# Front work ahead of a recurrent chain's first key product, and other PSUM banks for the gate chunks of the last two attention steps

## The edit

In the front part: VectorE starts block 3's gates and sums the router's parts ahead of the key convolution of block 2, runs the gate series ahead of the query convolution, the scans ahead of the value convolution, and the router here instead of within step 2. ScalarE takes the exponentials of the rates ahead of the 64-row copy, and the router's exponentials here. TensorE projects v1 of block 1 here instead of within step 2, between the 64-row joining and the turning of the rates; the router's sum goes to another bank and no longer waits for all rates; the wait for the copied rows moves from the first key product to the first query product. In the last two attention steps the gate chunks use WORK_B, WORK_B, WORK_A, WORK_A, the waits follow, and ScalarE copies U before the SiLU of v1.

```diff
-        Z_BANK = (WORK_B, WORK_A, WORK_B, WORK_A)
+        Z_BANK, Z_BANK_END = (WORK_B, WORK_A, WORK_B, WORK_A), (WORK_B, WORK_B, WORK_A, WORK_A)
...
+        def z_bank(b, c):
+            return (Z_BANK if is_block(b + 2) else Z_BANK_END)[c][:, 0:REP * HD]
...
             def score_sums():
                 pe.wait_ge(S_["score_parts"], 1)
-                pe.wait_ge(S_["exp_sum"], 3 * NSB)
-                pe.matmul(bank[7][:, 448:448 + EXPERTS], C["ones"], score_part[:, :], start=True, stop=True).then_inc(S_["scores_sum"], 1)
+                pe.matmul(bank[K_BANK][:, 0:EXPERTS], C["ones"], score_part[:, :], start=True, stop=True).then_inc(S_["scores_sum"], 1)
...  project_z
-                elif c == 1:
+                elif c == 1 and is_block(st + 1):
                     pe.wait_ge(S_["conv_v1"], CONV * st)
                 elif c == 2 and is_block(st + 1):
                     pe.wait_ge(S_["conv_k"], CONV * (st + 2))
-                elif c == 2:
-                    pe.wait_ge(S_["z_gate"], CPS * b + 1)
                 elif is_block(st + 1):
                     pe.wait_ge(S_["conv_q"], CONV * (st + 2))
+                elif c == 2:
+                    pe.wait_ge(S_["conv_v1"], CONV * st)
                 else:
-                    pe.wait_ge(S_["z_gate"], CPS * b + 2)
+                    pe.wait_ge(S_["z_gate"], CPS * b + c)
...  turn_v
-                    pe.wait_ge(S_["z_gate"], CPS * b + 3)
+                    pe.wait_ge(S_["z_gate"], CPS * b + (3 if is_block(st + 1) else 2))
...  chain_keys
                 if n == 0:
-                    pe.wait_ge(S_["rows"], NSB)
-                elif n == 2:
                     pe.wait_ge(S_["router_steps"], 1)
...
                 pe.wait_ge(S_["qd"], n + 1)
+                if n == 0:
+                    pe.wait_ge(S_["rows"], NSB)
+                elif n == 2:
+                    pe.wait_ge(S_["exp_sum"], 3 * NSB)
...  attention_step, TensorE
-                if turned:
+                if turned and st > 2:
                     project_v1(st)
...  the front, TensorE
             turn_k(1)
+            score_sums()
             project_v0(1)
             join_y32(0)
             project_z(1, 3)
             join_z32(0)
+            gate_sums(3)
             pair_matrices(1, 0)
             join_y64(0)
-            gate_sums(3)
+            project_v1(2)
             turn_rates(3)
-            score_sums()
...  ScalarE: rates(p) is cut into growth_rates(p), which ends with gate_sum(p, 0), rate_rows(p) and the other two gate sums
...  attention_step, ScalarE
-                if st == 2:
-                    routes()
-                if turned:
+                if turned and ahead:
                     silu(st - 1, "v1")
                 if chain:
                     chain_U(st - 2, 1)
+                if turned and not ahead:
+                    silu(st - 1, "v1")
...  the front, ScalarE
             put_z32(0)
+            growth_rates(3)
             put_y64(0)
-            rates(3)
+            gate_sum(3, 1)
+            gate_sum(3, 2)
+            rate_rows(3)
+            routes()
...  attention_step, VectorE
-                if st == 2:
-                    router()
...  the front, VectorE
-            convolve(2, "k")
             gate_start(3)
             score_parts()
+            convolve(2, "k")
             diagonal(0)
             decayed_query(0)
+            gate_series(3)
             convolve(2, "q")
-            gate_series(3)
-            convolve(1, "v0")
             for c in range(CPS):
                 scan(2, c)
             zero_state(0)
+            convolve(1, "v0")
+            router()
```

More of the change, by code:

```diff
@@ L445, in project_z @@
                     pe.wait_ge(S_["conv_k"], CONV * (st + 2))
-                elif c == 2:
-                    pe.wait_ge(S_["z_gate"], CPS * b + 1)
                 elif is_block(st + 1):
                     pe.wait_ge(S_["conv_q"], CONV * (st + 2))
+                elif c == 2:
+                    pe.wait_ge(S_["conv_v1"], CONV * st)
                 else:
-                    pe.wait_ge(S_["z_gate"], CPS * b + 2)
+                    pe.wait_ge(S_["z_gate"], CPS * b + c)
                 t = slice(sb * SB + c * P, sb * SB + (c + 1) * P)
                 for k in range(ND):
-                    i = split3(pe, Z_BANK[c][:, 0:REP * HD], xn_hi[:, k, t], xn_lo[:, k, t], w_hi["z"][:, k, :], w_lo["z"][:, k, :], k == 0, k == ND - 1)
+                    i = split3(pe, z_bank(b, c), xn_hi[:, k, t], xn_lo[:, k, t], w_hi["z"][:, k, :], w_lo["z"][:, k, :], k == 0, k == ND - 1)
                 i.then_inc(S_["z_proj"], 1)
@@ L832, in gate_sum, with growth_rates @@
                 act.activation(dst[:, gate_cols(p)], gate_bank(n), ACT.Exp).then_inc(S_["exp_sum"], 1)
-            def rates(p):
-                low, at = slice(0, CPS * HEADS), 2 * (p % 2)
+            def growth_rates(p):
                 act.wait_ge(S_["softplus"], p + 1)
@@ L838, in rates, with rate_rows @@
                 gate_sum(p, 0)
+            def rate_rows(p):
+                low, at = slice(0, CPS * HEADS), 2 * (p % 2)
                 act.wait_ge(S_["rows_turned"], p + 1)
@@ L844, in rates @@
                 act.copy(rows[low, at, 0:1], C["zero"][low, 0:1]).then_inc(S_["rows_zero"], 1)
+            def rates(p):
+                growth_rates(p)
+                rate_rows(p)
                 gate_sum(p, 1)
@@ L898, in put_z @@
                     act.wait_ge(S_["og"], 2 * (b - 2) + c // 2 + 1)
-                act.activation(z_gate[:, b % 2, c, :], Z_BANK[c][:, 0:REP * HD], ACT.Silu).then_inc(S_["z_gate"], 1)
+                act.activation(z_gate[:, b % 2, c, :], z_bank(b, c), ACT.Silu).then_inc(S_["z_gate"], 1)
             def squares_q(st):
@@ L1312, in router @@
                 dve.wait_ge(S_["scores_sum"], 1)
-                router_step(dve.tensor_copy(scores[:, :], bank[7][:, 448:448 + EXPERTS]))
+                router_step(dve.tensor_copy(scores[:, :], bank[K_BANK][:, 0:EXPERTS]))
                 router_step(dve.max(best[:, :], scores[:, :]))
```

## The computation

```python
xn = layernorm(x)
q, k, v = split(silu(causal_conv(xn @ W_qkv, conv_w)))     # 4 taps
z = xn @ W_z
beta, g = sigmoid(xn @ W_b), -exp(A_log) * softplus(xn @ W_a + dt_bias)
# per token, with q and k normalised:
S = S * exp(g)
v_adj = (v - k @ S) * beta
S = S + outer(k, v_adj)
o = q @ S
o = rmsnorm(o) * norm_weight * silu(z)
s = o @ W_out
# the experts: the two with the largest router logits, summed over all tokens
logits = xn @ gate_w.T
sel = top_k(logits.sum(0), 2);  rw = softmax(logits[:, sel])
y = sum_k rw[:, k] * (gelu(xn @ w1[sel_k] + b1) @ w2[sel_k] + b2)
out = x + s * silu(y)
```

## Baseline

| | |
|---|---|
| time, median of 3 runs | 2062.64 us (2061.41 to 2064.48) |
| the profiled execution's own time | 2061.25 us |
| its span in the profile | 2059.4 us |
| TensorE (PE) busy | 1995.4 us, 97% |
| TensorE's weight loads (PEld) busy | 1706.8 us, 83% |
| VectorE (DVE) busy | 1328.4 us, 65% |
| ScalarE (ACT) busy | 908.2 us, 44% |
| GpSimd (POOL) busy | 848.9 us, 41% |

### Its profile

The page is one execution under the profiler, slowest core; times in us unless marked ns, Lnnn a source line. Parts: engine busy times, 40 slices in busy tenths (PEclk is TensorE's granted clock), DMA queues, the critical chain, the costliest instruction groups (busy, mean ns, idle before and its releaser), DMA issues.

```text
span 2059.4 us, 39552 instructions
## 1 busy us (share of the span) xinstructions
PE 1995.4 (97%) x13730; PEld 1706.8 (83%) x13730; DVE 1328.4 (65%) x3001; ACT 908.2 (44%) x2525; POOL 848.9 (41%) x2221
## 2 busy tenths in 40 slices
PE   5789999999999999999999999999999999999999
PEld 3578888888888888888888888888888888887887
DVE  6768787777777787777776445555555444447442
ACT  4465556455556565555554432222333233224221
POOL 2456666666666675766666411000101110111111
PEclk9899999999999999999999999999999999999999
DMA  4233544443436344443433223433333534303441
GB/s 131 47 74 81 106 84 99 77 97 81 92 85 108 81 96 92 84 95 82 100 78 84 83 82 72 93 78 76 82 80 84 123 82 103 72 21 123 154 150 66
DMA packets 388023, 184.26 MB, mean 89 GB/s; under 512 B 249456, under 2 KB 369136, under 8 KB 385776
## 3 DMA queue, kind: packets, MB, share of 16 engines
q1 hardware_dynamic: 354640, 177.73, 36.9%
q10 hardware_dynamic: 33184, 4.01, 1.3%
HBM read 135.26 MB, written 46.40 MB: 88 GB/s over the span
## 4 chain that ended last, share of the span: by engine, by line
PE 68%; issue 11%; DVE 6%; DMA 5%; POOL 5%; ACT 3%; SPq 2%; ACTq 0%; POOLq 0%; DVEq 0%
PE bank L334 17%; PE bank L336 16%; PE bank L335 16%; DMA VT<-v_dram 4%; PE bank L566 2%; PE bank L575 2%; PE bank L549 2%; PE bank L469 2%; PE bank L585 2%; PE bank L557 2%; PE bank L528 2%; POOL V L1767 1%; PE bank L534 1%; POOL prod L1765 1%; POOL y_out L1821 1%
## 5 line engine op out<-in xcount | busy, mean ns | idle before, releaser
L1765 POOL TENSOR_TENSOR prod<-A_in,V 128x60 f32<-128x60 f32 (+24 forms) x992 | 303.5, 306 | 250.4 <-DMA A_in<-a_dram 180.0
L1767 POOL TENSOR_TENSOR V<-V,prod 128x60 f32<-128x60 f32 (+24 forms) x992 | 308.3, 311 | 77.7
L1099 ACT ACTIVATE hid<-bank,bias 128x512 f32<-128x512 f32 x128 | 88.3, 690 | 455.3 <-PE bank L336 453.5
L1811 POOL TENSOR_TENSOR ffn_w_lo<-ffn_raw,ffn_w_hi 128x1024 fp32r<-128x1024 f32 x32 | 77.9, 2437 | 470.0 <-ACT ffn_w_hi L1089 466.1
L1550 DVE TENSOR_TENSOR h_lo<-hid,h_hi 128x512 fp32r<-128x512 f32 x128 | 91.1, 712 | 265.7 <-ACT h_hi L1106 265.7
L1564 DVE SCALAR_TENSOR_TENSOR gate_acc<-bank,rw,gate_acc 128x512 f32<-128x512 f32 x240 | 177.6, 748 | 58.8 <-PE bank L336 58.8
L334 PE MATMUL bank<-ffn_w_hi,h_hi 128*128 128x512 f32 x512 | 199.6, 390 | 1.3 <-DVE h_lo L1550 1.0
L334 PE MATMUL bank<-xn_hi,ffn_w_hi 128*128 128x512 f32 x512 | 200.5, 392 | 0.0
L336 PE MATMUL bank<-xn_hi,ffn_w_lo 128*128 128x512 f32 x512 | 199.5, 390 | 0.0
L335 PE MATMUL bank<-xn_lo,ffn_w_hi 128*128 128x512 f32 x512 | 199.5, 390 | 0.0
L336 PE MATMUL bank<-ffn_w_hi,h_lo 128*128 128x512 f32 x512 | 199.4, 390 | 0.0
(11 more groups left out here) (224 smaller groups left out, 5156.7 us busy)
## 6 DMA issues: line engine op xcount, KB each, us to landing
E<-eg_dram SPq DMA_DIRECT2D x64, 256.0 KB, 7.7
A_in<-a_dram SPq DMA_DIRECT2D x32, 512.0 KB, 3.9
decb<-dec_dram SPq DMA_DIRECT2D x128, 128.0 KB, 4.0
og_dram<-og SPq DMA_DIRECT2D x64, 256.0 KB, 2.2
ffn_raw<-w SPq DMA_DIRECT2D x32, 512.0 KB, 3.9
og_x<-og_dram SPq DMA_DIRECT2D x256, 64.0 KB, 2.5
ogT_dram<-og_y SPq DMA_DIRECT2D x64, 256.0 KB, 2.4
og_in<-ogT_dram SPq DMA_DIRECT2D x16, 1024.0 KB, 5.1
```

Of the source, the lines that this page charges most:

```text
L1099: act.activation(hid[:, i % 2, :], bank[i % 4][:, :], ACT.Gelu_apprx_tanh, bias=bias1[:, k, f * NF + ft:f * NF + ft + 1]).then_inc(S_["gel ...
L1765: pool.tensor_tensor(prod[:, 0:m, 0:n], column, V[:, vb, 0:m, j:j + 1].to_broadcast([P, m, n]), MUL).then_inc(S_["product"], 1)
L1767: pool.tensor_tensor(V[:, vb, 0:m, j + 1:B32], V[:, vb, 0:m, j + 1:B32], prod[:, 0:m, 0:n], ADD).then_inc(S_["solve_step"], 1)
L1811: pool.tensor_tensor(fw[m, "lo", n % 2][:, :], raw[:, i % 2, :], fw[m, "hi", n % 2][:, :].bitcast(f32), SUB).then_inc(S_["ffn_lo"], 1)
```

## Measured

The edit hardly moved the run time (-0.34%).

| | before | after |
|---|---|---|
| time, median of 20 runs | 2063.04 us (2057.40 to 2071.63) | 2055.36 us (2050.02 to 2064.83) |
| ratio | | 0.9966, 95% interval 0.9955 to 0.9977 |
| the profiled execution's own time | 2061.25 us | 2050.02 us |
| its span | 2059.4 us | 2048.2 us |

The kernel is faster by 0.34%, 7.0 us of 2063 (the interval is 4.7 to 9.3 us). The two profiled executions differ by 11.2 us, more than the medians: single executions of either kernel differ by 14 to 15 us from the fastest to the slowest, and 1.84 us of the 11.2 lie ahead of anything that the change touches. So both traces are read from a common mark, the pair matrices of the second half of block 1, products of TensorE that stand ahead of the change in both kernels: 94.87 us before, 93.03 us after.

The account below looks back on a forecast made before the run. TensorE was taken to set the pace, busy 49.8 of the 50 us from 150 to 200, so only its idle time and half clock could be won. Terms 5 + 2 + 2.7, about 9.7 us, gave 2053 us, range 2048 to 2059.

Parts of the forecast that it names:

- The first term: Front, 64-row joining to the chain's first solve: TensorE's idle time and half clock go, credited 5 us.
- the full-clock case: Front, after 117 us: remaining TensorE work runs at full clock, first solve near 123.5 us, 7 us earlier.
- The reason that the prediction put first for this term: Front: the 12 products of the v1 projection go into the hole of 1.72 and 0.99 us of TensorE idle time.
- The second term: Second attention step: the router's steps leave it, removing TensorE waits of 1.01 and 1.61 us, credited 2 us.
- The third term: End: gate chunk 1 no longer waits 1.61 us for the value convolution in two steps, credited 2.7 of 3.2 us.

## Looking back

### Why the prediction was right, and where its terms were off

The main cause of the measured gain is the front: from the last common products to the chain's first solve TensorE needs 28.50 us instead of 36.01, because a hole (a stretch in which TensorE waits) of 1.72 and 0.99 us is gone, and with it 10 us at a granted clock of 0.54 that followed it. The kernel's time fell by 7.0 us (4.7 to 9.3), from 2063.04 to 2055.36 us in the medians. The prediction was 2053 us, with 2048 to 2059 as its range, so the measured median lies inside.

1. The first term was 5 us for an earlier first solve, between 7 at full clock and 4 at half clock. It measured 7.51 us, so the full-clock case came. The rows add up: the waits of 1.72 and 0.99 us went and one of 0.67 came, which is 2.04 us; three smaller waits ahead of it shrank by 0.89 (2.11 to 1.50, 0.49 to 0.37, 0.16 to none); 10 us at 0.54 clock, against 1.00, are 4.6 us by reckoning. That makes 7.5. Nearly all of these 10 us ran at the lower of the clock's two levels, 1.2 of 2.4 GHz: the v1 products started every 0.43 us there, and every 0.23 us after the change. The clock is the larger share, and it was shown by itself: with the 12 v1 products added in the hole of the old kernel, and left in their old place too, the stretch took 32.59 us instead of 36.01, at a clock of 1.00, although 2.84 us of work had come in. The Trainium skill, page "TensorE: Matmul & The Clock Gate", section "What's actually happening", says that "the default state is throttled, and activity releases the throttle". The trace agrees as far as it goes: before the change TensorE was busy 1.29 of the 4 us from 117 to 121, and then worked without a pause for 10 us at 0.54. Another trace with the old front shows the same, 36.03 us for the stretch and 0.53 for the clock.

2. The reason that the prediction put first for this term, that the v1 products fill the hole, is enough by itself for most of it, but it is not needed. Moved alone in the old kernel they bring the first solve 5.5 us nearer, with a time ratio of 0.9977 (0.9962 to 0.9992). But taken out of the changed kernel and put back in step 2 they cost nothing: the stretch to the first solve stays at 28.50 us, and the ratio to the old kernel is 0.9958 (0.9946 to 0.9971), where the whole change has 0.9966. The rest of the front (gate series, exponentials, scans and router earlier), of which the prediction named the gate series, leaves only 0.28 and 0.45 us of waiting and suffices by itself; what each of its parts does was not tried apart. Either way of closing the hole keeps the clock up through it; together they bring no more than the second alone. The early order is the better of the two: with the products moved alone, waits of 1.00, 0.67 and 1.85 us are left, the clock behind them is 0.87 from 129 to 139 us, and the gain falls from 5.5 to 3.8 us by block 1's first key product.

3. The second term was 2 us for the router's leaving step 2. Its two waits, 1.01 and 1.61 us, did go, but from the first solve to block 1's first key product only 0.81 us were won. TensorE arrived earlier and met a wait of 1.76 us for ScalarE's copy of U, behind the squares of q, a table load of 1.28 us and the SiLU of v0. That work stood there before as well; in the old kernel the first solve came 7.5 us later, so ScalarE had done with this work and waited 1.67 us for TensorE instead.

4. The third term, 2.7 us for the gate chunks at the end, was too large: from block 28's first key product to the experts' second layer the time fell by 1.14 us (117.05 to 115.91), by 1.62 with this part alone in the old kernel. Even these gains are not sure, since another trace with the old end took 115.61 us. The prediction had VectorE give a little back, and left the clock out. The last attention step but one won 2.94 us (31.81 to 28.87), more than its wait of 1.61, since in the old kernel that wait was followed by a clock of 0.66 from 1123 to 1128 us; this gain came in every trace with the new end (28.87 to 29.22 us, against 31.79 to 31.86). The last step gave back 1.85 us in these two traces (29.07 to 30.92). Not VectorE but ScalarE held it up: its copy of U stands behind its own DMA issues for the last block's inverse, which wait for GpSimd's last elimination, and TensorE waits 3.69 us for it. With these issues moved behind the copies of v the stretch took 112.86 us, 4.19 less than in the old kernel and 2.75 less than in its shortest trace with the old end, and the wait became 1.61 us, now for the inverse itself. With all the stores on the queue of the SP engine it took 115.12 us, since the four issues in a row took 3.29 us and the wait came back ahead of the joining. The Trainium skill, page "DMA: Bandwidth & Descriptors", section "Anatomy of one DMA — SWDGE (gpsimd) path", says in its account of GpSimd's path that the DMA engines do not wait on semaphores and that such a wait is held on the sequencer that issues. The trace agrees for ScalarE's queue too: its issue began 0.03 us after GpSimd's last step, and the copy of U behind it shows 6.10 us of idle time put down to issue.

The sum of the traces is 7.51 + 0.81 + 1.14 = 9.5 us, against 9.7 predicted; too little in the first term (2.5 us) and too much in the other two (1.2 and 1.6 us) cancelled, so that the sum came this close is luck, while the place of the main gain, the clock at the front, was foreseen. The middle of the attention, which the change does not touch, took 914.24 and 914.30 us in these two traces. The median time moved by 7.0 us (4.7 to 9.3), so the 9.5 us of the two traces lie just above its interval; the rest of the difference is not explained.

### What to carry to other kernels

A short hole in the work of an engine with a granted clock costs more than its length: here 2.7 us of waiting cost another 4.6 us by the slower work behind it. Price a hole by the clock of the stretch behind it, and look for the reorder that makes its inputs early as well as for work to put in it; here either closed it, and the second did not add to the first. Ahead of crediting a removed wait in full, list what the other engines' queues hold at the earlier time: here a DMA issue that waited on ScalarE held up the copy of U behind it, and TensorE 3.69 us with it.

### What the runs showed of the hardware that was not expected

A wait is not followed by the half clock each time, and not even the same wait in the same order of instructions: the old end's last wait of 1.61 us was followed by 0.66 over 5 us in the kernel before, and by 1.00 with the v1 products added at the front, some 1000 us earlier. The rows around the two waits show no reason for it. In the changed kernel TensorE was busy 4.46 of the 7 us from 118 to 125, with waits of 0.67 and 1.76 us, and the clock stayed at 1.00; with the v1 products moved alone, waits of 1.00, 0.67 and 1.85 us were followed by 0.93 and 0.87; in the changed kernel's last step 3.69 us were followed by 0.66 over the next 5 us:

```profile
1138.00:1145.00 7.00, 3.06 (x24) 2.75 (x24) 2.88 (x7) 1.25 (x4) 3.21 (x13) 1.00 0.12 19
1145.00:1150.00 5.00, 5.00 (x29) 4.62 (x28) 2.33 (x6) 2.49 (x8) 3.37 (x2) 0.66 0.35 58
```

And the same instructions vary nearly as much as the largest term here: from block 1's to block 28's first key product, where the order is the same in all of them, the eight traces took 908.1 to 915.2 us, with TensorE idle for 3.5 to 8.5 us, mostly ahead of the 32-row joining, which waits for the inverse to come through memory. A term of 1 us is read from marks within the trace, not from the time, and, as the end shows, from more than one trace.
